# Residual transfers issued by SyncE, square roots on ScalarE for the q/k norms, and later layer norms, in a gated attention block with two local-attention FFN layers

## What was changed

- The loads XE and HB and the stores XR and SO of the attention stages are issued by SyncE, in the list that also holds the transpositions, no longer by GpSimd. Tile 15 has its own XE buffer, in the space of SO. The loads of VG for layer 1 are issued by ScalarE, no longer by SyncE.
- In the plan of attention, the second half of the statistics, rstd, Y, the transposition of Y and the gain come 1.45 to 1.9 steps later, and `wo` of windows 0 and 1 is spread over 4 steps a tile.
- The power -0.5 on GpSimd is replaced by a maximum on VectorE, a square root on ScalarE and a reciprocal on VectorE; QN is made before the next tile's sum of squares, in two buffers.
- The three later weight loads of the first stage are issued after tiles 1, 4 and 7, with tiles planned 5 units apart, not 6.
- W1 starts with five slices for each column block, not four.

```diff
-        self.XE = [at(f"XE{j}", [128, D], F32, 76 + 4 * j) for j in range(3)]
+
+        self.XE = [at(f"XE{j}", [128, D], F32, (76, 80, 84, 96)[j]) for j in range(4)]
...
-        a = [5 + 6 * t for t in range(NT)]
-        w_at = [20, 35, 50, 65]
+        a = [5 + 5 * t for t in range(NT)]
+        w_at = [18, 32, 48, 64]
...
-                wo_at[16 * w + 20 + q + q // 2] = (4 * w + q // 2, q % 2)
+                wo_at[16 * w + 20 + (4 if w < 2 else 3) * (q // 2) + q % 2] = (4 * w + q // 2, q % 2)
...
-        for t, at in ((12, 67.3), (13, 68.3), (14, 69.3), (15, 71.3)):
+        for t, at in ((12, 67.3), (13, 68.3), (14, 70.3), (15, 71.3)):
...
-                    pool.append((tm + 1.4, "so_store", g[0]))
+                    sp.append((tm + 1.4, "so_store", g[0]))
...
-            slot = -1.0 if t < 3 else when_wo[(t - 3, 1)] + 3.3
-            at = max(t0 - 8, slot)
-            pool.append((at, "xe", t))
+            slot = -1.0 if t < 3 or t == 15 else when_wo[(t - 3, 1)] + 5.2
+            at = max(t0 - 6, slot)
+            if t == 15:
+                at = 66.0
+            sp.append((at, "xe", t))
             if l == 0:
-                act.append((min(at + 2.2, t0 + 0.4), "xe_norm", t))
-            pool.append((tm + 0.95, "xr_store", t))
-            pool.append((tm + 1.9, "hb", t))
+                act.append((max(at + 1.6, t0 - 0.6), "xe_norm", t))
+            sp.append((tm + 0.95, "xr_store", t))
+            sp.append((tm + 2.2, "hb", t))
             dve.append((tm + 0.76, "statA", t))
-            dve.append((tm + 2.85, "statB", t))
-            pool.append((tm + 2.95, "rstd", t))
-            act.append((tm + 3.25, "y", t))
-            sp.append((tm + 3.6, "t_y", t))
-            pool.append((tm + 4.9, "gain", t))
+            dve.append((tm + 4.3, "statB", t))
+            pool.append((tm + 4.4, "rstd", t))
+            act.append((tm + 4.9, "y", t))
+            sp.append((tm + 5.2, "t_y", t))
+            pool.append((tm + 6.8, "gain", t))
...
-            if t < 3:
-                e.dma_start(out=self.WS[t + 1][:],
-                            in_=wq[:, :, 512 * (t + 1):512 * (t + 2)]
-                            ).then_inc(S(f"ws{t + 1}"), 16)
             self.pool_scales(e, t)
+            if t in (1, 4, 7):
+
+                c = 1 + t // 3
+                e.dma_start(out=self.WS[c][:], in_=wq[:, :, 512 * c:512 * (c + 1)]
+                            ).then_inc(S(f"ws{c}"), 16)
...
-    def pool_rn(self, e, n, t):
-
-        S = self.S
-        s = t % 2
-        e.wait_ge(S("ssum"), n + 1)
-        e.tensor_scalar(self.SM[:, s, :], self.SS[:, s, :], 1e-24, None, op0=ALU.max
-                        ).then_inc(S("ssmax"), 1)
-        e.wait_ge(S("ssmax"), n + 1)
-        if n >= 2:
-            e.wait_ge(S("qn_made"), n - 1)
-        e.tensor_tensor(self.RN[:, s, :], self.SM[:, s, :], self.MH[:], op=ALU.pow
-                        ).then_inc(S("rn"), 1)
...
     def dve_ssum(self, e, n, t, SQ):
+
         S = self.S
         e.wait_ge(S("sq_made"), n + 1)
-        if n >= 2:
-            e.wait_ge(S("ssmax"), n - 1)
         e.tensor_reduce(self.SS[:, t % 2, :], SQ[:].rearrange("p (a b) -> p a b", b=64),
                         axis=AX.X, op=ALU.add).then_inc(S("ssum"), 1)
-
-    def dve_rot(self, e, n, t, bank, QN, T2, QR):
+        e.wait_ge(S("ssum"), n + 1)
+        e.tensor_scalar(self.SM[:, t % 2, :], self.SS[:, t % 2, :], 1e-24, None,
+                        op0=ALU.max).then_inc(S("ssmax"), 1)
+
+    def act_norm(self, e, n, t):
         S = self.S
         s = t % 2
+        e.wait_ge(S("ssmax"), n + 1)
+        e.activation(self.SM[:, s, :], self.SM[:, s, :], AF.Sqrt
+                     ).then_inc(S("norm"), 1)
+
+    def dve_qn(self, e, n, t, bank, QN):
+        S = self.S
+        s = t % 2
+        e.wait_ge(S("norm"), n + 1)
+        e.reciprocal(self.RN[:, s, :], self.SM[:, s, :]).then_inc(S("rn"), 1)
         e.wait_ge(S("rn"), n + 1)
-        e.tensor_tensor(QN[:].rearrange("p (a b) -> p a b", b=64),
+        e.tensor_tensor(QN[s][:].rearrange("p (a b) -> p a b", b=64),
                         self.P[:, bank:bank + 2, :].rearrange(
                             "p c (a b) -> p (c a) b", b=64),
                         self.RN[:, s, :].unsqueeze(2).broadcast_to([128, 16, 64]),
                         op=ALU.mult).then_inc(S("qn_made"), 1)
...
+            if q < NT:
+                self.act_norm(e, q, q)
...
-                self.dve_rot(e, q - 1, q - 1, 4 + 2 * ((q - 1) % 2), self.QN, self.T2,
-                             self.QR)
+                self.dve_rot(e, q - 1, q - 1, self.QN, self.T2, self.QR)
+            if q < NT:
+                self.dve_qn(e, q, q, 4 + 2 * (q % 2), self.QN)
...
-        for q in range(NT):
-            self.pool_rn(e, q, q)
...
+        if l == 1:
+
+            e.wait_ge(S("vgd_st"), 256)
+            e.wait_ge(S("x2_add"), 16)
+            e.wait_ge(S("sq_made"), 32)
+            e.wait_ge(S("v_mm"), 32)
+            for s in range(2):
+                e.wait_ge(S(f"xb_st{s}"), 384)
+            for s in range(3):
+                e.wait_ge(S(f"xg_st{s}"), 16 * (6, 5, 5)[s])
+            for s in range(2):
+                e.wait_ge(S(f"tq{s}"), 256)
+            for j in range(8):
+                e.dma_start(out=self.VG[0][:, 2 * j:2 * j + 2, :],
+                            in_=self.VGD[:, 2 * j:2 * j + 2, :]
+                            ).then_inc(S("vg_back"), 16)
         for _, what, g in self.att[l]["act"]:
...
-            if what == "t_p":
+            if what in ("xe", "xr_store", "hb", "so_store"):
+                self.residual_dma(e, l, what, g)
+            elif what == "t_p":
                 i = g
...
+    def residual_dma(self, e, l, what, g):
+
+        S = self.S
+        res = self.h["x"] if l == 0 else self.XF0
+        xr = self.XR[l]
+        if what == "xe":
+            t = g
+            if t == 15:
+                for s in range(2):
+                    e.wait_ge(S(f"so_st{s}"), 128 * (l + 1))
+            elif t >= 3:
+                e.wait_ge(S(f"xr_st{self.xs(t)}"), self.nxe(l, t) - 16)
+                e.wait_ge(S("y_made"), 16 * l + t - 2)
+            e.dma_start(out=self.XE[self.xs(t)][:], in_=res[t * 128:(t + 1) * 128, :]
+                        ).then_inc(S(f"xe{self.xs(t)}"), 16)
+        elif what == "xr_store":
+            t = g
+            e.wait_ge(S("wo_add"), 32 * l + self.nwo[l][(t, 1)] + 1)
+            e.dma_start(out=xr[1 + t * 128:1 + (t + 1) * 128, :],
+                        in_=self.XE[self.xs(t)][:]).then_inc(S(f"xr_st{self.xs(t)}"), 16)
+        elif what == "hb":
+            t = g
+            e.wait_ge(S(f"xr_st{self.xs(t)}"), self.nxe(l, t))
+            if t >= 2:
+                e.wait_ge(S("y_made"), 16 * l + t - 1)
+            e.dma_start(out=self.HB[t % 2][:],
+                        in_=xr[t * 128:(t + 1) * 128, 512:1024]
+                        ).then_inc(S(f"hb{t % 2}"), 16)
+        elif what == "so_store":
+            t, hh = g
+            n = 16 * l + self.nfill[l][g]
+            e.wait_ge(S("so_ev"), n + 1)
+            r0 = (8 * l + t) * 128
+            e.dma_start(out=self.SD[r0:r0 + 128, hh * 512:(hh + 1) * 512],
+                        in_=self.SO[n % 2][:]).then_inc(S(f"so_st{n % 2}"), 16)
...
+    def xs(self, t):
+
+        return 3 if t == 15 else t % 3
+
+    def nxe(self, l, t):
+        return 16 * (l + 1) if t == 15 else 16 * (5 * l + t // 3 + 1)
+
 
     def w1_order(self):
 
 
-        return [(m, c) for c in range(4) for m in range(4)] + \
-            [(m, c) for m in range(4, 18) for c in range(4)] + \
+        return [(m, c) for c in range(4) for m in range(5)] + \
+            [(m, c) for m in range(5, 18) for c in range(4)] + \
             [(m, c) for c in range(4) for m in range(18, KH)]
...
-        if n <= 16:
+        if n <= 20:
...
+                self.dve_qn(e, 16 + q, q, 4, self.QN5)
...
+                self.act_norm(e, n, q)
```

More of the change, by code:

```diff
@@ L219, in memory @@
         self.SQ = at("SQ", [128, D], BF16, 76)
-        self.QN = at("QN", [128, D], BF16, 78)
+        self.QN = [at(f"QN{j}", [128, D], BF16, (78, 86)[j]) for j in range(2)]
         self.T2 = at("T2", [128, D], BF16, 80)
@@ L256, in memory @@
         self.QR5 = [at(f"QRb{j}", [128, D], BF16, 56 + 2 * j) for j in range(2)]
-        self.QN5 = at("QNb", [128, D], BF16, 196)
+        self.QN5 = [at(f"QNb{j}", [128, D], BF16, (196, 204)[j]) for j in range(2)]
         self.T25 = at("T2b", [128, D], BF16, 198)
@@ L313, in plan_attention @@
         done = 0
-        for i in range(64):
+        for i in range(66):
             pos = 0.2
@@ L567, in dve_rot @@
                         op=ALU.mult).then_inc(S("qn_made"), 1)
+    def dve_rot(self, e, n, t, QN, T2, QR):
+        S = self.S
+        s = t % 2
         e.wait_ge(S("qn_made"), n + 1)
-        q4 = QN[:].rearrange("p (a h b) -> p a h b", a=2, b=64)
+        q4 = QN[s][:].rearrange("p (a h b) -> p a h b", a=2, b=64)
```

(29 more changed lines are left out.)

## The program it belongs to

```python
xn = layernorm(x)                               # x: [8, 2048, 1024]
# s: gated block; its attention is over features, so only row sums of a softmax are used
n2   = layernorm(xn) * ln_g + ln_b
v, gate = split(silu(n2 @ W_hidden + b_hidden))
qk   = silu(n2 @ W_qk + b_qk)
sim  = (qk*g0 + b0).T @ (qk*g1 + b1) / 2048
s    = (v * softmax(sim).sum(-1) * gate) @ W_out + b_out + xn
# f: two layers
f = xn
for l in (0, 1):
    q, k, v = split(shift_token(f) @ wqkv[l])   # 8 heads of 64
    q, k = rotary_xpos(l2norm(q)*q_scale[l], l2norm(k)*k_scale[l])
    f = f + local_attention(q, k, v, window=512, look_back=1) @ wo[l]
    h = layernorm(shift_token(f)) * lg[l] + lb[l]
    a, g = split(h @ w1[l] + b1[l])
    f = f + (a * gelu(g)) @ w2[l] + b2[l]
out = x + s * silu(f)
```

## Where the time went without the edit

| | before |
|---|---|
| time, median of three runs | 2523.22 us |
| the profiled execution: its own time / its span | 2516.08 us / 2514.5 us |
| PE (TensorE matmul) busy | 2070.0 us, 82% |
| DVE (VectorE) busy | 917.1 us, 36% |
| ACT (ScalarE) busy | 701.0 us, 28% |
| POOL (GpSimd) busy | 630.3 us, 25% |
| q0, software DMA queue: MB, share of 16 engines | 126.65 MB, 27.3% |
| q1, hardware DMA queue: MB, share of 16 engines | 141.83 MB, 26.4% |
| chain of waits: PE / DMA / issue / POOL / DVE / ACT | 65 / 15 / 5 / 5 / 5 / 3% |

### Its profile

The page is one execution under the profiler, slowest core; times in us unless marked ns, Lnnn a source line. Parts: engine busy times, 40 slices in busy tenths (PEclk is TensorE's granted clock), DMA queues, the critical chain, the costliest instruction groups (busy, mean ns, idle before and its releaser), DMA issues.

```text
span 2514.5 us, 29236 instructions; the slowest of 8 cores (2495.5 to 2514.5 us)
## 1 busy us (share of the span) xinstructions
PE 2070.0 (82%) x9744; PEld 882.0 (35%) x9744; DVE 917.1 (36%) x1465; ACT 701.0 (28%) x1225; POOL 630.3 (25%) x940
## 2 busy tenths in 40 slices
PE   3999997799966657379999999825776488999998
PEld 1334442344422222134444444311332133444443
DVE  3405555522225455231222244324664332222244
ACT  1421131233335444221112111113443231112221
POOL 3313204400011333241101333320323342100244
PEclk9999999999988777699999999966887689999999
DMA  8426423374256767737523555366776846540365
GB/s 157 107 44 126 134 30 59 56 100 63 44 79 129 155 136 156 136 92 104 81 38 56 139 123 125 84 126 123 169 157 136 145 121 98 78 55 17 126 205 188
DMA packets 413433, 270.34 MB, mean 108 GB/s; under 512 B 291620, under 2 KB 373798, under 8 KB 413288
## 3 DMA queue, kind: packets, MB, share of 16 engines
q0 software_dynamic: 106400, 126.65, 27.3%
q1 hardware_dynamic: 306888, 141.83, 26.4%
HBM read 212.33 MB, written 54.53 MB: 106 GB/s over the span
## 4 chain that ended last, share of the span: by engine, by line
PE 65%; DMA 15%; issue 5%; POOL 5%; DVE 5%; ACT 3%; SPq 1%; DVEq 0%; POOLq 0%; ACTq 0%
PE P L1437 22%; PE P L1546 13%; PE P L943 9%; PE P L654 5%; DMA NTT<-Y 5%; PE P L627 5%; DMA HB<-XR 4%; DMA PT<-PB 3%; POOL NTT L1355 3%; PE P L839 3%; PE P L1570 3%; DMA XR<-XE 1%; PE P L1136 1%; ACT PB L1224 1%; DMA NTT<-NB 1%
## 5 line engine op out<-in xcount | busy, mean ns | idle before, releaser
L1437 PE MATMUL P<-NTT,W 128*128 128x512 bf16 x2752 | 614.2, 386 | 86.2 <-ACT PB L1224 51.2
L1437 PEld LDWEIGHTS P<-NTT,W 128*128 128x128 bf16 x2752 | 272.2, 99 | 425.5 <-issue 113.3
L1546 PE MATMUL P<-W,PR 128*128 128x512 bf16 (+1 forms) x1408 | 318.1, 380 | 0.0
L1471 DVE SCALAR_TENSOR_TENSOR PR<-P,CF,GE 128x512 bf16<-128x512 f32 (+1 forms) x176 | 131.8, 749 | 446.7 <-ACT GE L1454 439.0
L1454 ACT ACTIVATE GE<-P,CF 128x512 bf16<-128x512 f32 x168 | 115.2, 686 | 446.3 <-PE P L1437 446.3
L1224 ACT ACTIVATE PB<-P,AM 128x640 bf16<-128x640 f32 (+4 forms) x256 | 183.1, 720 | 195.5 <-DVE ARZ L1174 109.2
L943 PE MATMUL P<-NTT,WH 128*128 128x512 bf16 x1024 | 221.2, 379 | 0.8 <-ACT V L871 0.8
L1166 DVE TENSOR_REDUCE AM<-P 128x2 f32<-128x1280 f32 (+4 forms) x128 | 168.9, 1321 | 102.4 <-PE P L1076 53.4
L1546 PEld LDWEIGHTS P<-W,PR 128*128 128x128 bf16 (+1 forms) x1408 | 133.3, 98 | 185.2 <-issue 38.4
L1355 POOL TENSOR_SCALAR NTT<-NTT,CF 128x128 bf16<-128x128 bf16 x256 | 112.1, 446 | 129.0 <-DMA NTT<-Y 128.6
L943 PEld LDWEIGHTS P<-NTT,WH 128*128 128x128 bf16 x1024 | 100.1, 98 | 121.9 <-issue 1.3
(11 more groups left out here) (165 smaller groups left out, 2335.2 us busy)
## 6 DMA issues: line engine op xcount, KB each, us to landing
W<-w1ag POOLq DMA_DIRECT2D x42, 512.0 KB, 6.5
X<-x SPq DMA_DIRECT2D x32, 512.0 KB, 6.6
XR<-XE POOLq DMA_DIRECT2D x32, 512.0 KB, 5.1
XG<-XR SPq DMA_DIRECT2D x32, 512.0 KB, 4.6
W<-w2p POOLq DMA_DIRECT2D x22, 512.0 KB, 8.0
X<-x POOLq DMA_DIRECT2D x16, 512.0 KB, 4.8
WH<-whs POOLq DMA_DIRECT2D x16, 512.0 KB, 8.6
SD<-SO POOLq DMA_DIRECT2D x32, 256.0 KB, 3.4
```

The lines of the kernel that those rows point to most:

```text
L1437: i = e.matmul(self.P[:, p + j, :], self.W1[m % 7][:, k, j * 128:(j + 1) * 128], self.NTT[:, k, c * 512:(c + 1) * 512], start=(k == 0), st ...
L1471: e.scalar_tensor_tensor(self.PR[c][r, m, :], self.P[r, p, :], self.CF[r, col:col + 1], self.GE[n % 4][r, :], op0=ALU.add, op1=ALU.mult).t ...
L1546: i = e.matmul(self.P[:, b0 + hh, :], self.PR[t // 4][r, m, (t % 4) * 128:(t % 4 + 1) * 128], self.W2[r, m, hh * 512:(hh + 1) * 512], star ...
```

## Timing with the edit

Run time went down by 8.8%.

The changed kernel takes 2301.29 us (executions of 2298.83 to 2301.68); the kernel before, on the same chip, 2523.22 us. Some executions are 2 to 8% longer, and the cores of one die then show a lower granted clock (here one of 2424.85 and one of 2635.03 us); all times and ratios from here on leave these out. The ratio is 0.912, with an interval of 0.910 to 0.914. The profiled execution spans 2299.9 us on its slowest core. That is 222 us off, where the forecast sum was 97 us.

The account below looks back on a forecast made before the run. Where the change acts, chains between engines, not TensorE, were taken to bound the kernel. Terms 35 + 10 + 8 + 24 + 20 = 97 us off 2523 us; predicted 2425 us, range 2375 to 2485.

Parts of the forecast that it names:

- the middle of attention: Middle of attention, both layers: residual chain no longer waits behind GpSimd's gains, DMA at 0.76 leaves little; 10 us a layer, 20 in all.
- End of attention: End of attention, both layers: HB leaves GpSimd's queue behind the W1 loads for SyncE's; 12 us off each, 24 in all.
- Projections of layer 0: Layer 0 projections: power goes, QN precedes the next sum of squares, TensorE sets a period near 6 us; 35 us off.
- Middle stage: Middle stage: W2's matmuls hide the chain; only the last three tiles gain 2.9 us each, with a hand-over; 10 us in all.
- Start: First stage: the first transposition waited on, 19.3 us behind three weight loads, gains from issuing these later; 8 us off.
- The danger named: Attention: SyncE's HB load waits for the store, holding back transpositions of probabilities; 5 us for 32 tiles, 2606 us; slower 0.05.

## Afterwards

### Why the prediction was right in direction and wrong in size

The change took the kernel from 2523 to 2301 us; 2425 us was forecast, with a range down to 2375 us. The main cause of the gain is the layer norm between the attention steps: VectorE and ScalarE, which work in order, had stood 188.5 and 264.9 us in all at the half tile HB that was read back from memory, and at what follows from it, and held up the softmax meanwhile. In the changed kernel these waits are 13.1 and 50.9 us, and the 64 steps of attention 0 fell from 340.4 to 250.2 us. With the old plan of attention and GpSimd issuing the residual transfers again, all else as changed, the waits were back at 189.0 and 265.8 us, the steps at 339.9 us, and the kernel took 2440 us: these two parts carry 139 of the 222 us.

- **The step that failed: the middle of attention.** The residual chain behind GpSimd's gains was given 10 us a layer, because the DMA engines' share was already 0.76. Up to the exponential of step 60, four steps before the end, attention 0 became 57.6 us shorter (298.8 to 241.2 us) and attention 1 51.7 us (314.3 to 262.6 us). With neither part in, the first was as long as before (298.5 us) and the second 8.7 us shorter. So the wait and its place were seen, and the term was sized at a fifth of what it was. A mean share of 0.76 was no ceiling: much the same work (36.7 MB, then 34.1 MB) ran at 0.86 and 188 GB/s, not 147. The share was low in the stalls and high between them, as the kernel before shows from 800 to 1050 us (DMA share in 40 slices of 6.25 us, in tenths):

```profile
DMA  8849569339499783952986198198981971791999
```

  The waits of the same stretch, ScalarE 72.4 us for the norm's scale (NMR) and VectorE 51.7 us for HB out of 250 us, were in the trace and were not priced.
- **Which part did it.** With GpSimd issuing again and the later places kept, the kernel took 2325 us. With SyncE issuing and the old places, 2361 us. With neither, 2440 us. So the places are worth 115 us alone and the issuer 80 us alone, 139 us together. Against the kernel with neither, moving only the gain behind the next tile's HB gave 49 us, all the later places without the spread of the output projection 75 us, and the spread added to them 40 us more; the spread alone made it 33 us slower. The prediction had said only that the chain no longer waits behind the gains. That is a part of it: with the gain alone moved, VectorE still waited 145.9 us for HB, with the users later too 29.4 us. The last 40 us are not this wait, which is 32.0 us with the spread.
- **End of attention.** The prediction read 18.7 us for HB behind the W1 loads in GpSimd's queue and took 12 us off in each layer. The wait was there, and it cost more: in layer 0 VectorE stood 30.9 us, ScalarE 31.8 us and TensorE 28.0 us, all before the first matmul of W1. The row of 82 us that the prediction took for the stretch around it starts at 1050 us, where the wait was almost over. From the exponential of step 60 to the first matmul of W2 layer 0 became 28.7 us shorter (374.0 to 345.3 us), and to the last matmul of W1 layer 1 became 22.0 us shorter (369.0 to 347.0 us). Of this 8.8 and 5.3 us came with neither part in, which leaves 36.6 us where 24 us were forecast. HB did get free: its median landing in that stretch (925 to 1021 us) is 4.6 us in the changed kernel. But the loads of W1 then delayed something else. In the chain of the changed kernel (start us, us, what) the wait is for a transposition of probabilities, and TensorE stands for it:

```profile
929.82 3.55 POOL W L1405 x4
...
940.24 18.79 DMA PT<-PB
```

```profile
959.27 2.34 PE L1109 MATMUL P<-PT,V 128*64 128x512 bf16 x16 [17.07 <-DMA PT<-PB]
```

  The transfers that collide had changed places. TensorE has this wait, 15.9 and 16.4 us, also with the old plan and SyncE issuing, and with GpSimd issuing and only the gain later; with neither part it is 0.6 us. From the last exponential to the first matmul of W2 the changed kernel takes 331.6 us and the one with neither part 323.3 us, so 8 us of the gain were given back here.
- **Projections of layer 0.** Forecast 35 us, measured 41.5 us: mechanism and size held. TensorE had waited 29.8 us for QN in this stage, and QN for GpSimd's power of 2.9 us; now TensorE waits 1.0 us for it. Timeline of the changed kernel:

```profile
434.60 0.17 DVE L549 TENSOR_SCALAR SM<-SS 128x16 f32<-128x16 f32 x1
...
434.87 0.21 ACT L556 ACTIVATE SM<-SM 128x16 f32<-128x16 f32 x1 [0.45 <-DVE SM L549]
...
436.78 0.25 DVE L563 RECIPROCAL RN<-SM 128x16 f32<-128x16 f32 x1
...
437.13 1.23 DVE L565 TENSOR_TENSOR QN<-P,RN 128x1024 bf16<-128x1024 f32 x1
...
438.74 3.62 PE L845 MATMUL P<-WQ,HT 128*128 128x512 bf16 x16
```

  The next tile starts 5.18 us after the last (433.56 to 438.74 us), where 6 us were forecast; in the kernel before it was 7.5 or 9.1 us, 8.1 us on average. TensorE is busy 91.8 of 95.5 us. Squares, copies and square roots alternate on ScalarE here, and 32 square roots brought 2 more loads of function tables, one for each layer (8 in all before, 10 now). The Trainium skill (ScalarE: Activation LUTs, Table sets: the hidden batching unit) says that functions come in sets, that cheap ones are in every set, and that a square root and an exponential lie in different sets. The trace agrees for these two functions: in layer 1 a load of 1.28 us stands at the first square root, and the next one at the exponential of attention.
- **Middle stage.** Forecast 10 us, from the last three tiles; measured 9.2 us. TensorE's waits for QN there are three in both kernels, 17.9 us before and 9.6 us after.
- **Put at nothing.** The order of W1, the extra buffer of tile 15 and the loads of VG had no term. With neither later places nor SyncE as issuer, W1 of layer 0 was still 8.6 us shorter than in the kernel before, and the stretch from the middle stage to the end of W1 of layer 1 16.7 us. Which of the three did it stays open.
- **Start.** In the kernel before, the first long wait was 19.3 us for a transposition behind three weight loads; 8 us were forecast for issuing these later. This step failed too. TensorE was busy 8 us more within the first 50 us, but the stage ended only 1.7 us earlier. The chain of the changed kernel:

```profile
15.62 12.49 DMA NTT<-NB
40.56 11.79 DMA NTT<-NB
64.74 11.68 DMA NTT<-NB
```

  One long wait became three shorter ones; each begins 1.1 to 1.2 us after one of the spread weight loads is issued (at 14.49, 39.35 and 63.52 us).
- **The danger named** was SyncE waiting in order for the store ahead of HB, 5 us for each of 32 tiles, 160 us in all. With SyncE issuing at the old, tighter places that wait was 26.8 us over the whole execution, at most 2.9 us at a time; in the changed kernel it is 5.7 us. The planned distance of 1.25 steps between store and HB, about 4.9 us at 250 us for 64 steps, covers a store that lands in 3.1 us.
- On the issuer, the Trainium skill (DMA: Bandwidth & Descriptors, Issuing engines are not separate DMA queues) says that issuing from several engines saves only the issuing engine's time. The measurement here goes beyond that: with places and work the same, moving the copies from GpSimd to SyncE took 24 us off (29 to 32 us by the ratios to the kernel before on each chip) and Y's transposition landed in 3.1 us, not 5.5 us. How much of the 24 us is GpSimd's own waiting for stores, and how much the landing, no run told apart.

### What to carry to other kernels

In a program of lists worked through in order, place whatever uses a round trip through memory as far behind it as the buffers allow, and look at the waits of every engine in that stretch before setting a ceiling by a mean DMA share: stalls pull the mean down. Moving an issue and moving its users cure the same stall, so their gains do not add (115 and 80 us gave 139 us), and half of a plan can be worse than none (the spread alone cost 33 us). Large loads that are moved away from one waiter meet the next one; ask what else is in flight where they now land.

### What was not expected of the hardware

- The same copies in SyncE's queue with the transpositions did not delay these: the median landing of PT<-PB in the middle of attention went from 4.2 to 3.7 us and of NTT<-Y from 8.1 to 3.1 us, while the core moved 188 GB/s, not 147. The queue is not the only thing that does this: with GpSimd issuing and only the gain planned later, NTT<-Y landed in 3.7 us over the whole execution, and in 7.0 us with neither part.
- The granted clock gave something on top: in the middle of attention it rose from 0.74 to 0.87 when TensorE's idle time fell from 101 to 44 us, and about the same matmuls took 12 us less busy time.
